# The state-space kernel computed inside the linear attention's batches instead of in a stage of its own

**Trace summary.** One profiled execution on the slowest core, in us unless ns is written; L12 is line 12 of the kernel. 1 busy time (PEld: TensorE's weight loads), 2 busy tenths in 40 slices (PEclk: granted clock), 3 DMA queues, 4 the chain that ended last, 5 costly groups with the idle time before them and its releaser, 6 DMA issues. The chain is left out here.

```text
span 3728.9 us, 77507 instructions
## 1 busy us (share of the span) xinstructions
PE 2883.6 (77%) x28667; PEld 2042.3 (55%) x28667; DVE 2459.3 (66%) x7148; ACT 1968.3 (53%) x3803; POOL 1542.9 (41%) x1205
## 2 busy tenths in 40 slices
PE   2899999888747579998999999956645637858945
PEld 1677777656537555565455555534433437845645
DVE  6688888756537778956656555549982534568944
ACT  2677777644416746654555555444422723556636
POOL 3545545322257615400545545523221247815433
PEclk9999999999858889989999999977767857979958
DMA  4333333131112210000000000000006012210012
GB/s 135 55 53 57 52 57 54 32 101 48 47 37 71 88 36 29 2 1 1 2 2 2 2 2 2 2 1 18 18 26 209 12 37 61 86 45 10 2 34 92
DMA packets 103265, 150.91 MB, mean 40 GB/s; under 512 B 26266, under 2 KB 76524, under 8 KB 101756
## 3 DMA queue, kind: packets, MB, share of 16 engines
q1 hardware_dynamic: 91546, 123.11, 13.2%
q0 software_dynamic: 10912, 22.70, 1.8%
q10 hardware_dynamic: 434, 0.15, 0.0%
HBM read 81.13 MB, written 49.04 MB: 35 GB/s over the span
## 5 line engine op out<-in xcount | busy, mean ns | idle before, releaser
L458 DVE TENSOR_REDUCE MX<-banks 128x8 f32<-128x1152 f32 x128 | 173.1, 1353 | 102.8 <-PE banks L275 102.7
L1714 POOL DMA_INDIRECT sorted_rows<-SRC,IDX x160 | 157.5, 984 | 171.0 <-DVE IDX L1843 125.6
L2450 POOL TENSOR_TENSOR SM<-SM,RZ 128x1232 f32<-128x1232 f32 x64 | 143.8, 2247 | 190.5 <-DVE RZ L2492 189.4
L1727 POOL DMA_INDIRECT expert_results<-Y,DST x181 | 178.0, 983 | 96.6 <-DVE DST L1910 42.2
L427 POOL TENSOR_TENSOR KT<-KT,FL 128x512 f32<-128x512 f32 x64 | 81.7, 1276 | 303.4 <-DVE FL L447 303.4
L1496 PE MATMUL banks<-XC,WR 128*128 128x128 f32 x1448 | 198.7, 281 | 3.7 <-ACT XC L1616 3.6
L384 ACT COPY PT<-banks 128x384 f32<-128x384 f32 x384 | 170.1, 477 | 49.0 <-PE banks L285 45.1
L285 PE MATMUL banks<-sb_c_ident,SM 128*128 128x128 f32 x1152 | 183.3, 286 | 9.9 <-ACT PT L384 9.3
L2434 ACT COPY PT<-banks 77x512 f32<-77x512 f32 x256 | 142.8, 582 | 87.8 <-PE banks L2353 85.0
L1496 PEld LDWEIGHTS banks<-XC,WR 128*128 128x128 f32 x1448 | 180.9, 196 | 8.1 <-ACT XC L1616 7.3
L2779 POOL TENSOR_TENSOR KQ<-T,EX 128x1024 f32<-128x1024 f32 x32 | 75.3, 2353 | 253.9 <-ACT EX L2760 253.9
(11 more groups left out here) (571 smaller groups left out, 8648.5 us busy)
## 6 DMA issues: line engine op xcount, KB each, us to landing
FL<-RAW SPq DMA_DIRECT2D x512, 64.0 KB, 2.3
sorted_rows<-in_zeros_dram SPq DMA_DIRECT2D x33, 528.0 KB, 8.5
XR<-sorted_rows SPq DMA_DIRECT2D x181, 66.0 KB
SRC<-expert_results SPq DMA_DIRECT2D x16, 512.0 KB, 8.1
T<-s4d_k_dram SPq DMA_DIRECT2D x8, 1024.0 KB, 10.4
weight_region<-in_l_ffn__wall_dram SPq DMA_DIRECT2D x1, 4112.0 KB
film_dram<-F SPq DMA_DIRECT2D x8, 512.0 KB, 2.9
FO<-film_dram SPq DMA_DIRECT2D x8, 512.0 KB, 4.5
```

Source lines behind the costliest of these rows:

```text
L458: nc.vector.tensor_reduce(MX[:, n % 2], sc, AXX, ALU.max).then_inc(s.mx, 1)
L1714: nc.gpsimd.indirect_dma_start(out=rows, out_offset=bass.IndirectOffsetOnAxis(ap=IDX[:, k, t:t + 1], axis=0), in_=SRC[:, t, k, :], in_offs ...
L1727: nc.gpsimd.indirect_dma_start(out=results, out_offset=bass.IndirectOffsetOnAxis(ap=DST[:, j % ST:j % ST + 1], axis=0), in_=Y[:, j % ST, : ...
L2450: nc.gpsimd.tensor_tensor(SM[:, t % 3], SM[:, t % 3], bc(RZ[:, t % 2, :].unsqueeze(2), [P, H, L]), ALU.mult).then_inc(s.nm, 1)
```

**Starting point.**

- Time, median of 3 runs: 3728.27 us (3728.16 to 3736.5)
- Profiled execution: its time, its span: 3730.7 us, 3728.9 us
- TensorE busy: 2883.6 us (77%)
- VectorE busy: 2459.3 us (66%)
- ScalarE busy: 1968.3 us (53%)
- GpSimd busy: 1542.9 us (41%)
- Linear attention, VectorE's first gate step to its last: 1772.9 to 2392.4 us
- Five steps of one half's angle reduction on VectorE: 36.98 to 45.30 us

**Task.**

```python
dt = jnp.exp(log_dt)
A = A_re + 1j * A_im
C = C_re + 1j * C_im
dtA = dt[:, None] * A
dC = C * (jnp.exp(dtA) - 1.0) / A
powers = jnp.exp(dtA[:, :, None] * jnp.arange(L))
K = 2.0 * jnp.einsum('dn,dnl->dl', dC, powers).real
```

**Change tried.**

`s4d_kernel` goes. A class `StateKernel` holds the same arithmetic cut into steps. After batch c of the linear attention every engine does step c of it, if there is one: steps 0 and 1 prepare, 2 to 11 compute the first half of the features, 14 to 22 the second. The matmuls of a half are one more unit of TensorE, `SUM`, after batches 12 and 23, and VectorE copies its result behind the copy of the next `K1` unit. VectorE also takes over the products that GpSimd made, and works in place in smaller buffers; the angles of a half are reduced in two quarters. ScalarE loads the table of the sine and then the one of the exponential again in steps 7 and 19. The first stage now loads what `l0_attn` needs and starts the later loads on the ScalarE queue; `l0_attn` waits for those at its end.

```diff
                     sp.wait_ge(f, 128 * (NP * NR // 2))
+                sp.wait_ge(E.loaded, E.later)
...
+            if n == "K1" and c - 1 in guest.SUMS:
+                ORDER.append(("ks", guest.SUMS[c - 1]))
+        if c >= 0:
+            ORDER.append(("k", c))
+            if c in guest.SUMS:
+                ORDER.append(("SUM", guest.SUMS[c]))
...
+            elif n == "SUM":
+                guest.copied(eng, t)
...
+        guest.sums = lambda h: pair(("SUM", h))
         with nc.Block() as block:
+            @block.sync
+            def _(sp):
+                guest.transfers(sp)
...
+                    elif n == "SUM":
+                        ins = guest.tensor(pe, t, pr)
...
+                    elif n == "k":
+                        guest.scalar(act, t)
...
+                    elif n == "k":
+                        guest.vector(dve, t)
+                    elif n == "ks":
+                        ready(dve, ("SUM", t))
+                        guest.keep(dve, t)
...
-def s4d_kernel(nc, E, k_dram, prefetch=()):
...
+class StateKernel:
+
     NA, NJ = 8, 16
...
+    SUMS = {12: 0, 23: 1}
...
+        self.KK = sb("KK", [P, HD // 2 * NT])
+        self.KS = self.KK[0:NA, 0:HD * NJ].rearrange("a (d j) -> a d j", j=NJ)
+        self.PH = sb("PH", [P, HD, NT]); self.ER = sb("ER", [P, HD, NJ + NA])
...
+    def transfers(self, sp):
+        s, NJ = self.s, self.NJ
+        for t, ap in self.w.values():
+            sp.dma_start(t[:], ap).then_inc(s.k_in, 16)
+        sp.dma_start(self.k_dram[:, 0:P], self.dram["zeros"][0:P, 0:P]).then_inc(s.k_st0, 16)
+        for h in range(2):
+            sp.wait_ge(s.ks, h + 1)
+            sp.dma_start(self.k_dram[self.part(h), P:2 * P].rearrange("d (a j) -> a d j", j=NJ), self.KS).then_inc(s.k_st, 16)
+        sp.wait_ge(s.k_st, 32)
+        sp.wait_ge(s.k_st0, 16)
+    def scalar(self, act, step):
+        nc, s = self.nc, self.s
+        def grow(h):
+            act.wait_ge(s.era, h + 1)
+            nc.scalar.activation(self.ER[:], self.ER[:], ACT.Exp).then_inc(s.er, 1)
+        def turn(h):
+            act.wait_ge(s.rc, 2 * h + 2)
+            nc.scalar.activation(self.PH[:], self.PH[:], ACT.Sin).then_inc(s.si, 1)
+            nc.scalar.preload_act_table_set(EXP_LN)
+        if step == 0:
+            act.wait_ge(s.k_in, 16 * len(self.w))
+            nc.scalar.activation(self.DT, self.known("log_dt")[:], ACT.Exp).then_inc(s.dt, 1)
+        elif step == 1:
+            act.wait_ge(s.dta, 2)
+            nc.scalar.activation(self.E1[:], self.ARE[:], ACT.Exp).then_inc(s.exp1, 1)
+        elif step == 3:
+            grow(0)
+        elif step == 7:
+            act.wait_ge(s.q6, 1)
+            nc.scalar.activation(self.A1[:], self.A1[:], ACT.Sin).then_inc(s.sin1, 1)
+            turn(0)
+        elif step == 15:
+            grow(1)
+        elif step == 19:
+            turn(1)
+    def tensor(self, pe, h, out):
+        s, NA, NJ = self.s, self.NA, self.NJ
+        pe.wait_ge(s.z, h + 1)
+        pe.wait_ge(s.g, h + 1)
+        for i in range(self.HD):
+            ins = self.nc.tensor.matmul(out[0:NA, i * NJ:(i + 1) * NJ], self.PH[:, i, NJ:NJ + NA], self.ER[:, i, 0:NJ], start=True, stop=True)
+        return ins
+    def copied(self, eng, h):
+        eng.wait_ge(self.s.ks0, h + 1)
+    def keep(self, dve, h):
+        v, s = self.nc.vector, self.s
+        v.tensor_copy(self.KK[0:self.NA, 0:self.HD * self.NJ], self.sums(h)[0:self.NA, :]).then_inc(s.ks0, 1)
+        dve.wait_ge(s.ks0, h + 1)
+        v.tensor_tensor(self.KS[0:1, :, 0], self.KS[0:1, :, 0], self.known("dskip")[:, self.part(h)], ALU.add).then_inc(s.ks, 1)
+    def vector(self, dve, step):
+        v, s, HD, NA, NJ, NT = self.nc.vector, self.s, self.HD, self.NA, self.NJ, self.NT
+        A1, K1, T, PH, ER = self.A1, self.K1, self.T, self.PH, self.ER
+        spread = lambda x, h, n: bc(x[:, self.part(h)].unsqueeze(2), [P, HD, n])
+        over = lambda x, n: bc(x[:, 0:n].unsqueeze(1), [P, HD, n])
+        def rates(h):
+            v.tensor_tensor(ER[:], spread(self.ARE, h, NJ + NA), over(self.times, NJ + NA), ALU.mult).then_inc(s.era, 1)
+        def turns(h):
+            v.tensor_tensor(PH[:], spread(self.AIM, h, NT), over(self.times, NT), ALU.mult).then_inc(s.ph0, 1)
+        def shift(h):
+            dve.wait_ge(s.ph0, h + 1)
+            v.tensor_tensor(PH[:], PH[:], over(self.phase, NT), ALU.add).then_inc(s.ph, 1)
+        def reduce_angle(h, q):
+            n = 2 * h + q + 1
+            ph = PH[:, q * HD // 2:(q + 1) * HD // 2].rearrange("p d t -> p (d t)")
+            kk = self.KK[:]
+            dve.wait_ge(s.ph, h + 1)
+            v.tensor_scalar(kk, ph, 1.0 / (2 * math.pi), MAGIC, ALU.mult, ALU.add).then_inc(s.kk, 1)
+            dve.wait_ge(s.kk, n)
+            v.tensor_scalar(kk, kk, MAGIC, None, ALU.subtract).then_inc(s.kr, 1)
+            dve.wait_ge(s.kr, n)
+            v.scalar_tensor_tensor(ph, kk, -TWO_PI_HI, ph, ALU.mult, ALU.add).then_inc(s.r1, 1)
+            dve.wait_ge(s.r1, n)
+            v.scalar_tensor_tensor(ph, kk, -TWO_PI_LO, ph, ALU.mult, ALU.add).then_inc(s.r2, 1)
+            dve.wait_ge(s.r2, n)
+            v.tensor_scalar(ph, ph, 3.1415925, -3.1415925, ALU.min, ALU.max).then_inc(s.rc, 1)
+        def link(ins, n):
+            ins.then_inc(s.prod, 1)
+            dve.wait_ge(s.prod, n)
...
+        grown, real, imag = ER[:, :, 0:NJ], PH[:, :, NJ:NJ + NA], PH[:, :, NJ + NA:NT]
+        def wave(h):
+            dve.wait_ge(s.si, h + 1)
+            dve.wait_ge(s.er, h + 1)
+            v.tensor_tensor(grown, PH[:, :, 0:NJ], grown, ALU.mult).then_inc(s.z, 1)
+        def weights(h):
+            dve.wait_ge(s.pq, 1)
+            v.tensor_tensor(real, real, spread(self.PC, h, NA), ALU.mult).then_inc(s.m1, 1)
+            v.tensor_tensor(imag, imag, spread(self.QC, h, NA), ALU.mult).then_inc(s.m2, 1)
+        def weigh(h):
+            dve.wait_ge(s.m1, h + 1)
+            dve.wait_ge(s.m2, h + 1)
+            v.tensor_tensor(real, imag, real, ALU.add).then_inc(s.g0, 1)
+            dve.wait_ge(s.g0, h + 1)
+            v.tensor_tensor(real, real, ER[:, :, NJ:NJ + NA], ALU.mult).then_inc(s.g, 1)
+        if step == 0:
+            dve.wait_ge(s.dt, 1)
+            v.tensor_tensor(self.ARE[:], self.known("a_re")[:], self.DT, ALU.mult).then_inc(s.dta, 1)
+            v.tensor_tensor(self.AIM[:], self.known("a_im")[:], self.DT, ALU.mult).then_inc(s.dta, 1)
+        elif step == 1:
+            dve.wait_ge(s.dta, 2)
...
+        elif step == 2:
+            rates(0)
+        elif step == 3:
+            turns(0)
+        elif step == 4:
+            shift(0)
+        elif step == 5:
+            reduce_angle(0, 0)
+        elif step == 6:
+            reduce_angle(0, 1)
+        elif step == 8:
+            first_coefficients()
+        elif step == 9:
+            last_coefficients()
+            wave(0)
+        elif step == 10:
+            weights(0)
+        elif step == 11:
+            weigh(0)
+        elif step == 14:
+            rates(1)
+        elif step == 15:
+            turns(1)
+        elif step == 16:
+            shift(1)
+        elif step == 17:
+            dve.wait_ge(s.k_st, 16)
+            reduce_angle(1, 0)
+        elif step == 18:
+            reduce_angle(1, 1)
+        elif step == 20:
+            wave(1)
+        elif step == 21:
+            weights(1)
+        elif step == 22:
+            weigh(1)
...
+def load_block(nc, E, todo, later):
...
+    E.later = 16 * len(later)
...
+                for dst, src in later:
+                    act.dma_start(dst, src).then_inc(E.loaded, 16)
...
-                load_block(nc, mine)
-                run("s4d", s4d_kernel, k_dram=k_dram, prefetch=ready + later)
+            load_block(nc, E, ready, later)
...
-        run("l2_attn", gla)
+        with sublayer(nc, STATE) as (s, ctx):
+            run("l2_attn", gla, guest=StateKernel(nc, E, s, ctx, dram, k_dram))
```

More of the change, by code:

```diff
@@ L2526, in l3_xattn, with gla @@
 def l3_xattn(nc, E, **kw): xattn16(nc, E, **kw)
-def gla(nc, E):
+def gla(nc, E, guest):
     W, PS = E.w, E.ps
@@ L3252, in _, with __init__ @@
                         modulate(i - 1)
-def s4d_kernel(nc, E, k_dram, prefetch=()):
-    W, PS = E.w, E.ps
+STATE = ("dt dta kk kr r1 r2 rc er era si q1 q2 q3 q4 q5 q6 sin1 exp1 prod pq z m1 m2 g0 g ph0 ph ks0 ks k_st0 k_st k_in")
+class StateKernel:
     NA, NJ = 8, 16
[L3260 to L3263, removed]
+    SUMS = {12: 0, 23: 1}
+    def __init__(self, nc, E, s, ctx, dram, k_dram):
@@ L3264, in s4d_kernel @@
         sb = E.scratch(ctx)
[L3265 to L3358, removed]
-                    v.tensor_tensor(T[1][:], W.a_im, W.a_im, ALU.mult)
-                    v.tensor_tensor(NI[:], er, si, ALU.mult)
-                    link(v.tensor_tensor(NR_[:], er, co, ALU.mult))
-                    v.tensor_tensor(T[0][:], T[0][:], T[1][:], ALU.add)
-                    link(v.tensor_scalar(NR_[:], NR_[:], 1.0, None, ALU.subtract))
```

(145 more changed lines are left out.)

**Outcome.** The kernel needs nearly the same time, 0.36% more.

The changed kernel takes 3745.59 us (median of 13 runs, 3730.46 to 3752.27), the kernel before 3731.60 us (13 runs). The ratio is 1.0036, with a 95% interval of 1.0024 to 1.0047: slower by 14 us, where 3715 us was forecast. The profiled execution took 3741.14 us, with a span of 3739.3 us.

What follows compares the result with a forecast made beforehand. The prediction took TensorE to bound the linear attention (98.31 of 100 us). From 3728.3 us it took 42 for the opening and added 7 (matmuls), 9 (copy wait), 12 (VectorE's steps) and 2 (barrier): 3716, predicted as 3715 us, range 3695 to 3733.

Steps and rivals of the forecast that it cites:

- VectorE's steps: Linear attention: steps up to 4 us vanish in VectorE's idle time; the four angle reductions and the coefficients cost 12 us.
- The opening: Start of the kernel: first transpose near 25 instead of 72.61 us, 47 us saved, less 5 us: 42 us.
- the half-swap transfers: Behind the first rotation: small transfers slowed by the rest of the loads, 5 us taken off the saving.
- The added matmuls and the wait for the copy of their results: Linear attention: TensorE's small matmuls, 7 us; bank pair copied out late, 9 us (4 to 5 per half).
- The rival in the prediction: Linear attention: each VectorE step two to three times its length beside GpSimd, 54 instead of 12 us; 3745 us; slower 0.10.

**Why the prediction was wrong.**

**Main cause.** The change gains 42.5 us at the start and loses 56 us inside the linear attention (3690.0 us with the new opening alone, 3745.6 us with everything). The largest part of the loss, about 40 us, is in the batches with VectorE's steps. These were put behind the last unit of a batch, where GpSimd runs three to four multiplications in a row, and VectorE's copies, scalar operations and two-input operations on SBUF were held until the multiplication under way had ended. A 128x1024 operation that takes 0.69 us alone took 2.39 us there, ending 0.54 us after GpSimd's. The same quarter of the angle reduction took 7.8 us in that place, 4.5 us in the same place with GpSimd's work cut to slivers, and 4.5 us moved to where GpSimd is idle. That move alone took the kernel from 3745.6 to 3722.2 us and the cost of the steps from about 40 to about 13 us. So about 27 of the 40 us came from the place beside GpSimd; the 13 us are what the steps cost there at their solo length.

The Trainium skill, "SBUF — State Buffer", section "Who interferes with whom", says that a VectorE instruction with two SBUF inputs, or a copy or scalar operation in a mode with two ports, contends with GpSimd, and that whoever starts first gets the pair of ports for the whole instruction. By that rule a short operation waits out the GpSimd operation in progress. The traces agree: even an operation of 128x128 took 1.99 us in the coefficient step instead of 0.28 us. They agree in the other order too: a GpSimd multiplication that started beside a held VectorE operation took 2.36 instead of 1.89 us.

**The opening, forecast at 42 us: right.** The first transpose came 42.9 us earlier (29.75 against 72.61 us), and the opening alone is worth 42.5 us (39 to 54 us). Two errors cancelled: the transpose was expected near 25 us, and 5 us were to be lost on the half-swap transfers beside the later loads, of which nothing shows (32 of them were issued in 24.88 us, 24.75 us before). That 42 was met this closely is luck.

**The added matmuls and the wait for the copy of their results, forecast at 7 + 9 us: right in sum, in part by luck.** The batches around the two units of added matmuls grew by 17.2 us. TensorE's wait was 9.3 us, as forecast. With the results copied out before the readout of the K1 unit, 12.4 us went away: 7.7 us of waiting, and the rest with the clock, which no longer fell behind that wait. The batches then cost 4.9 us more than before, 1.6 us of waiting included, so the matmuls lengthened the stage by about 3 us and not by 7, and the missing 4 us were made up by the clock, which the prediction had left out.

**VectorE's steps, forecast at 12 us and measured at about 40 us: the term that failed.** The argument was that VectorE has about 4 us idle per batch, that steps of up to 4 us vanish in it and only longer ones show, "stretched when GpSimd works beside them". It named the stretch, and priced it at almost nothing: its 8.3 us for half of the angles were read from a stretch in which GpSimd was busy for 0.00 us. Measured, a quarter of the reduction took 7.8 instead of 4.5 us and a pair of 128x512 products 4.8 instead of 1.4 us, so that even small steps filled the gap. With the steps where GpSimd is idle the linear attention grew by 34.2 us, of which about 21 us belongs to the sums: some 13 us for the steps. The 12 us were about right for operations at their solo length.

The evidence stood in the profile of before, in the stage that was removed. VectorE and GpSimd at 7.5 us:

```profile
7.40 0.23 DVE L3323 TENSOR_SCALAR A<-AIM 128x128 f32<-128x128 f32 x1
7.45 2.81 POOL L3309 TENSOR_TENSOR ER<-ARE,sb_k_times 128x1536 f32<-128x1536 f32 x1 [2.02 <-DVE AIM L3320]
7.54 2.80 DVE L3324 COPY A<-AIM 128x128 f32<-128x128 f32 x1
```

A copy of 128x128 takes 2.80 us as soon as a GpSimd operation of 2.81 us has started, where the operation just before it, of the same size, took 0.23 us. The old linear attention shows it as well: one operation of VectorE on 128x1024 elements (L2824) took 0.85 to 1.49 us in the 24 batches where a GpSimd operation was under way, and 0.69 us in the other 8.

**The rival in the prediction named the right outcome.** It had every step run two to three times its length beside GpSimd, with 54 instead of 12 us for the steps and less saved at the start, and gave 3745 us. The mechanism is the one that the runs show. That the number was met is luck, by a slip in the sum: with its own 54 us the sum is 3728 - 42 + 7 + 9 + 54 + 2 = 3758 us, before anything is taken off the saving. The steps cost about 40 us and nothing less was saved. In view of the rows above, the mechanism deserved more than a chance of 0.10.

**A term that was missing: the clock.** Idle time and added matmuls do not make up the 57.4 us by which the linear attention grew. TensorE's idle time grew by 35.5 us and its busy time by 21.9 us, while the added matmuls account for about 7 us (two bursts of 3.57 us before the change). The other 15 us or so are the same matmuls at a lower granted clock, by an estimate from these sums: it was 0.97 over the changed attention, 0.99 over the old one, and 0.84 to 0.93 in most batches with or right behind a long wait.

**What to carry to other kernels.**

Before work is moved into the idle time of VectorE, look at what GpSimd does in those same microseconds, and price each operation by the longest GpSimd operation that can be under way when it starts. Here the first operation of a step and the second each lost about 1.7 us, at 128x128 elements (1.99 instead of 0.28 us) as at 128x2048 (4.00 instead of 2.27 us); later ones of the step found GpSimd idle and ran free. So a step of one long operation lost 1.7 us and one of two short ones 3.4 us. The better slot is one where not VectorE alone is idle but GpSimd too. In a stage where TensorE is busy for 98 of 100 us, keep a bank pair's readout from standing behind added work: the position of a copy in the order was worth 12 us here, for two copies. Even the better slot is not free: with the steps there, TensorE waited 11.6 us for the copy behind them.

**What was not expected of the hardware.**

- A single wait of TensorE within an otherwise full stage lowers the clock that is granted to it behind the wait. All eight waits of 3.7 to 4.6 us in three traces (the changed kernel, the one with VectorE's steps moved, the one with the sums copied early) were followed by a granted clock of 0.50, the lower of its two levels, for about 3 to 6 us. In the batch with the first wait of 4.6 us, 306 matmul records took 23.31 us at a mean of 0.88, and 20.65 us at 1.00 with the wait nearly removed. Shorter waits did it in some executions and not in others: the wait of 2.4 us in the first coefficient step's batch was followed by 0.50 in the changed kernel (from 1952.7 us) and by 1.00 in the one with the sums copied early.
- Not all of VectorE's operations are held by GpSimd. The gate readout, a two-input operation with one input in PSUM, took 1.22 us with GpSimd busy or idle, and a reduction of 128x1024 elements from SBUF 1.21 us with GpSimd under way; a clamp of 128x32 on SBUF took 2.23 us beside GpSimd's product, and 0.18 us without it. So the kind of operation and the place of its operands decide whether it is held, and not its size.
